# A sort of graph edges: the last two stages ahead of a layout change, taken half by half

**Profiler page.** One profiled execution on the slowest core, in us unless ns is written; L12 is line 12 of the kernel. 1 busy time (PEld: TensorE's weight loads), 2 busy tenths in 40 slices (PEclk: granted clock), 3 DMA queues, 4 the chain that ended last, 5 costly groups with the idle time before them and its releaser, 6 DMA issues.

```text
span 2327.5 us, 46498 instructions
## 1 busy us (share of the span) xinstructions
PE 1643.2 (71%) x16530; PEld 982.0 (42%) x16530; DVE 1975.3 (85%) x1656; ACT 1576.9 (68%) x2163; POOL 608.2 (26%) x297
## 2 busy tenths in 40 slices
PE   2432578888899999999956666765566765666663
PEld 1322258888555555555533222324222333323332
DVE  9788589999799999999971899981799991699995
ACT  1110058888687888788845788874888882888882
POOL 1000000000111111111100465650365660265551
PEclk7655789999899999999978799997899997799998
DMA  1000036655566666666610222210122210122220
GB/s 38 1 0 0 0 133 241 239 234 236 146 113 102 111 104 112 101 111 102 115 23 23 67 82 70 76 42 24 53 82 71 76 55 11 52 81 72 75 69 21
DMA packets 220497, 195.65 MB, mean 84 GB/s; under 512 B 103494, under 2 KB 184518, under 8 KB 220352
## 3 DMA queue, kind: packets, MB, share of 16 engines
q1 hardware_dynamic: 138352, 173.13, 23.2%
q0 software_dynamic: 82000, 20.49, 9.2%
HBM read 104.69 MB, written 88.85 MB: 83 GB/s over the span
## 4 chain that ended last, share of the span: by engine, by line
DVE 56%; issue 19%; PE 18%; ACT 3%; SPq 1%; DVEq 1%; DMA 0%; POOL 0%; ACTq 0%; POOLq 0%
DVE chosen L1419 24%; DVE wts L1253 6%; DVE hot L1213 6%; PE acc L682 6%; DVE key L1125 4%; DVE wts L1248 4%; DVE key L1126 3%; DVE cnt L1242 3%; PE acc L781 2%; PE acc L844 2%; PE acc L608 2%; PE acc L772 1%; PE acc L690 1%; ACT u_row L978 1%; PE acc L718 1%
## 5 line engine op out<-in xcount | busy, mean ns | idle before, releaser
L1419 DVE SCALAR_TENSOR_TENSOR chosen<-u_row,knee,acc 128x1664 f32<-128x1664 f32 (+1 forms) x450 | 807.5, 1875 | 19.4 <-ACT c_side L1042 15.4
L562 POOL TENSOR_TENSOR chosen<-chosen,c_side 128x1664 f32<-128x1664 f32 (+1 forms) x150 | 486.4, 3243 | 444.1 <-ACT chosen L1049 444.1
L844 PE MATMUL acc<-chosen,v_sb 128*32 128x384 f32 (+1 forms) x4800 | 450.0, 517 | 14.0 <-DVE chosen L1419 12.2
L535 POOL DMA_DIRECT2D counts<-cnt x125 | 110.7, 886 | 1062.7 <-DVE cnt L1242 803.6
L829 PE MATMUL acc<-ident,c 128*128 128x128 bf16 x1875 | 138.2, 227 | 275.0 <-DVE chosen L1419 245.5
L1046 ACT ACTIVATE chosen<-u_row,neg_knee 128x1664 f32<-128x1664 f32 (+1 forms) x150 | 244.4, 1629 | 100.2 <-PE acc L844 100.2
L1213 DVE TENSOR_TENSOR hot<-stair,vals 128x4096 bf16<-128x4096 bf16 x128 | 281.9, 2274 | 0.5 <-DVE hot L1204 0.5
L682 PE MATMUL acc<-hot 128*128 128x128 bf16 x4096 | 251.7, 220 | 32.1 <-DVE hot L1213 32.0
L829 PEld LDWEIGHTS acc<-ident,c 128*128 128x128 bf16 x1875 | 112.1, 102 | 379.4 <-DVE chosen L1419 346.7
L690 PE MATMUL acc<-qk_all 32*128 32x512 f32 x2000 | 248.9, 471 | 7.9 <-ACT wts L939 2.9
L682 PEld LDWEIGHTS acc<-hot 128*128 128x128 bf16 x4096 | 230.6, 98 | 53.3 <-ACT held L930 50.4
(11 more groups left out here) (195 smaller groups left out, 1674.7 us busy)
## 6 DMA issues: line engine op xcount, KB each, us to landing
snaps<-held SPq DMA_DIRECT2D x128, 512.0 KB, 3.3
r_in<-snaps SPq DMA_DIRECT2D x626, 64.0 KB, 2.1
c<-counts SPq DMA_DIRECT2D x75, 416.0 KB, 3.2
c<-counts SPq DMA_DIRECT2D x75, 384.0 KB, 3.1
counts<-cnt POOLq DMA_DIRECT2D x125, 160.0 KB, 3.5
out_dram<-chosen SPq DMA_DIRECT2D x1, 1152.0 KB
edge<-in_src_dram SPq DMA_DIRECT2D x1, 390.6 KB
edge<-in_dst_dram SPq DMA_DIRECT2D x1, 390.6 KB
```

The source lines that it names most:

```text
L562: nc.gpsimd.tensor_tensor(out_w, out_w, c_side[:, n % 2, 0:w], ALU.mult).then_inc(s_pooled, 1)
L844: last = nc.tensor.matmul(acc[HS * h:HS * h + HS, q, 0:w], h_sb[:, b, HS * h:HS * h + HS], chosen[:, (n * HEADS + h) % WS, q * w:(q + 1) * w],
L1419: nc.vector.scalar_tensor_tensor(chosen[:, (n * HEADS + h) % WS, 0:w], u_row[:, h, GFROM[c] * P:GFROM[c] * P + w], knee[:, b, h:h + 1], ps ...
```

**Timings so far.**

- Median of 3 runs: 2331.65 us (2328.85 to 2333.91)
- Profiled execution, own time: 2329.14 us
- Its span: 2327.5 us
- DVE busy: 1975.3 us (85%)
- PE busy: 1643.2 us (71%)
- ACT busy: 1576.9 us (68%)
- Chain that ended last: DVE 56%, issue 19%, PE 18%, ACT 3%

**Task.**

```python
def reference(x, src, dst, ...):
    edge_index = jnp.stack([src, dst])
    x = _layernorm(x + _L0_gnn_ref(x, qW, kW, vW, src, dst))   # attention along edges, segment sums by src
    x = _layernorm(x + _L1_gnn_ref(x, edge_index, W, att_src, att_dst, bias))   # three GAT layers
    return x
```

**Modification.** The last two stages ahead of a layout change (spans 2 and 1) are taken by halves of the free axis: both stages of the left half, then both of the right half, instead of the span-2 stage over the whole width and then the span-1 stage in halves. This holds for the last two lanes stages ahead of each `to_columns` (10 of them), and for the last two columns stages ahead of `to_lanes` where the level has at least three columns stages (`deep`, 7 of 9 changes). The count of operations for which TensorE waits ahead of each half is changed accordingly.

```diff
+        def deep(top):
+
+            return top >= 2
+
         def sorted_after(k, part):
...
-            ops = 2 + 2 * stages + 2
+            ops = 2 + 2 * stages + 4
...
             def to_columns(k):
                 buf, ops = sorted_after(k - 1, "lanes")
                 for half in range(2):
-                    pe.wait_ge(s_sort, ops - 2 + 2 * half)
+                    pe.wait_ge(s_sort, ops - 4 + 4 * half)
...
             def to_lanes(k):
                 buf, ops = sorted_after(k, "columns")
                 for half in range(2):
-                    pe.wait_ge(s_sort, ops - 2 + 2 * half)
+                    late = 4 if deep(k - LANE_LEVELS - 1) else 2
+                    pe.wait_ge(s_sort, ops - late + late * half)
...
+            def last_two():
+
+                nonlocal ops
+                dve.wait_ge(s_sort, ops)
+                for lo, hi in ((0, SF // 2), (SF // 2, SF)):
+                    a, b = key[:, now, lo:hi], key[:, 1 - now, lo:hi]
+                    exchange(a, a, b, 2, False)
+                    ops += 2
+                    dve.wait_ge(s_sort, ops)
+                    exchange(b, b, a, 1, False)
+                    ops += 2
+
             for k in range(1, LANE_LEVELS + 1):
-                for j in range(k - 1, -1, -1):
-                    stage(2 ** j, mirror=(j == k - 1), split=(k == LANE_LEVELS and j == 0))
+                for j in range(k - 1, 1 if k == LANE_LEVELS else -1, -1):
+                    stage(2 ** j, mirror=(j == k - 1))
+            last_two()
             for k in range(LANE_LEVELS + 1, LEVELS + 1):
                 top = k - LANE_LEVELS - 1
-                for j in range(top, -1, -1):
+                pair = deep(top) and k < LEVELS
+                for j in range(top, 1 if pair else -1, -1):
                     stage(2 ** j, move=2 * top if j == top else None, split=(j == top and halved(top)) or (j == 0 and k < LEVELS))
+                if pair:
+                    last_two()
                 if k < LEVELS:
-                    for j in range(LANE_LEVELS - 1, -1, -1):
-                        stage(2 ** j, move=2 * top + 1 if j == LANE_LEVELS - 1 else None, split=j in (0, LANE_LEVELS - 1))
+                    for j in range(LANE_LEVELS - 1, 1, -1):
+                        stage(2 ** j, move=2 * top + 1 if j == LANE_LEVELS - 1 else None, split=j == LANE_LEVELS - 1)
+                    last_two()
```

More of the change, by code:

```diff
@@ L350, in sorted_after @@
                 stages += top + 1
-                ops += 2 * (top + 1) + 2 * len({j for j in range(top + 1) if j == top and halved(top) or j == 0 and level < LEVELS})
+                ops += 2 * (top + 1) + 2 * len({j for j in range(top + 1) if j == top and halved(top) or level < LEVELS and (j == 0 or j == 1 and deep(top))})
                 if (level, part) != (k, "columns"):
                     stages += LANE_LEVELS
-                    ops += 2 * LANE_LEVELS + 4
+                    ops += 2 * LANE_LEVELS + 6
             return stages % 2, ops
```

**Estimate beforehand.** The prediction took the sort to be bound by one chain, DVE's exchanges and TensorE's moves to columns. Its terms, -5.2 us for moves to columns and +0.1 us for moves to lanes, gave about -5.1 us: 2326.5 us, range 2322 to 2330.5.

**Effect.** New time over old: 0.9981, so close to no change.

| | before | after |
|---|---|---|
| Median | 2331.62 us (2328.85 to 2334.8, 13 runs) | 2326.96 us (2325.43 to 2330.26, 13 runs) |
| Ratio, 95% interval | | 0.9981 [0.9972, 0.999] |
| Profiled execution, own time / span | 2329.14 / 2327.5 us | 2328.25 / 2326.6 us |
| Sort's end (start of the gaps operation) | 257.37 us | 253.70 us |
| Start of the stage that builds the counts (first memset of `hot`) | 308.69 us | 306.38 us |

The kernel became 4.7 us faster; by the interval of the ratio the gain is 2.3 to 6.5 us (0.0010 and 0.0028 of 2331.62). The two profiled executions differ by 0.9 us only: the one of before lies low and the one of after high among their runs, which spread by 5 to 6 us each. So the traces are compared here stage by stage and not by their ends.

The account below looks back on a forecast made before the run.

Parts of the forecast that it names:

- the line of 0.2%: Whole kernel: the gain was put close to this line (4.7 us), with much chance for no change.
- The step on the moves to columns: Sort, ten moves from lanes to columns: TensorE starts earlier, each gains 0.50 to 0.54 us, 5.0 to 5.4 us in ten.
- The step on the moves to lanes: Sort, seven of nine moves from columns to lanes: no gain, within 0.1 us each.
- one loss of 0.26 us: The move to lanes where TensorE was quicker (1.33 us for both halves): second block begins at 3.07 instead of 2.8 us.
- The strongest way to the other side: TensorE's clock stays low: seven moves to lanes lose 0.5 us each, ten others gain little; about 2333 us, no chance given.

**Why the prediction was right in its time and wrong in two of its terms.**

The forecast was 5.1 us less, 2326.5 us, with the gain near the line of 0.2%. The kernel took 2326.96 us, 0.19% less than before (by the interval 0.10 to 0.28%). That 4.7 us came so close to 5.1 is partly luck: in the trace the sort, to which the whole forecast belongs, gained 3.67 us.

**Main cause.** Ahead of each of the ten moves from lanes to columns, the left half of the keys is now ready earlier, as DVE does the second-to-last stage of the right half behind it: TensorE starts 1.61 instead of 2.14 us after the second-to-last stage began. It then works 3.78 us without a gap, as the right half, though later, is ready before TensorE is done with the left. Everything behind it in the move comes 0.53 us earlier. With this part of the change alone, the sort ended 4.87 us earlier and the kernel took 0.9978 [0.997, 0.9987] of its time; with only the stages ahead of the moves to lanes taken by halves the sort ended 0.91 us later and the time was 1.0003 [0.9994, 1.0012]. A delay of 30.2 us put behind the sort made the kernel 31.0 us slower (27.3 to 34.1), so the sort's end is on the path that sets the end, as the forecast had said, as far as this interval tells.

**The step on the moves to columns was right in mechanism**: 0.50 to 0.54 us each was forecast, and six of the nine that stand alone gave 0.53 to 0.56. The other three gave 0.24, 0.36 and 0.44, because in the kernel before TensorE had done these three moves in 3.48 to 3.69 us instead of 3.78, with a faster clock in a part of each, and took 3.78 in the changed kernel. The term was 5.0 to 5.4 us for ten; the nine gave 4.28, and the first one, with the move to lanes right behind it, 0.72.

**The step on the moves to lanes missed its size.** The forecast read the sort's chain of waits as DVE's exchanges and the moves to columns, with nothing else waited for; the moves to lanes hold 5.9% of the same chain. "None, within 0.1 us each", and one loss of 0.26 us, was the forecast; the sum took only +0.1 us, less than that one loss. Measured in the trace of the whole change: 0.07 to 0.09 us lost in five, 0.19 in one and 0.73 in one, 1.32 us in all. The reason that the forecast gave is there: TensorE's second block of four transposes waits 0.35 us for the right half, and TensorE is done 2.58 us after its start instead of 1.97, for a start 0.53 us earlier: 0.08 us lost. But 0.65 us of the largest loss is not the order of the halves: with the old order in this move and only the moves to columns changed, it lost 0.65 us too, because TensorE did the eight transposes in 1.97 instead of 1.33 us. Against that kernel the new order costs 0.74 us in all seven, 0.08 in six of them.

**What the sum left out is TensorE's clock.** The granted clock in the stretch of 93 to 98 us was 0.84 before and 0.50 after, and in the 11 us around sixteen 128x512 matmuls behind the sort 1.00 before and 0.84 after; they took 8.80 instead of 7.11 us. A granted clock of 0.50 is TensorE's 1.2 GHz level and 1.00 its 2.4 GHz level. In the sort TensorE works in bursts of about 1 to 4 us with pauses of up to 11 us, and which burst found the faster level was not the same in the traces of the two kernels, nor quite in two traces of the same sort code, whose ends lie 0.41 us apart. The Trainium skill, "TensorE: Matmul & The Clock Gate", section "Part 1: The HAM clock gate", describes the same two levels, the slow one as the default that activity releases, and says that the number of slow matmuls differs from run to run of one kernel. The traces agree on the levels (granted clock of 0.50 and of 1.00, and 1.97 and 1.33 us for the same eight transposes). In the profiled executions 3.67 us were left at the sort's end, 2.31 us when the counts began and 0.34 us at the last block of the first attention layer.

**The strongest way to the other side** was that the pause in the moves to lanes and a lower clock eat the gain, for about 2333 us. Both are in the traces, in part: 1.32 us lost in the moves to lanes, 0.6 us in the three moves to columns that had been quicker before, and 1.36 us behind the sort (52.68 instead of 51.32 us up to the counts). But the moves to lanes did not lose 0.5 us each, and TensorE's lower clock did not keep the moves to columns from their gain, since six of them had run at it before too (about 3.78 us in both kernels).

**What stays open.** The median gain, 4.7 us, is larger than the 2.3 us that the profiled pair has left at the start of the counts and the 0.9 us at its end. Over the 13 runs of each kernel the lowest time fell by 3.4 us and the highest by 4.5, which fits the sort's 3.67 better than the pair does. The interval, 2.3 to 6.5 us, goes no further, and executions of one kernel spread by 5 us and more; the sixteen matmuls behind the sort took 8.80 us in the traces of the three kernels whose sort ends earlier and in that of the delayed one, and 7.1 us in the two others, but each trace is one execution, and how often a kernel has which was not measured. So that the clock makes up the difference between the traced gain and the median is not shown.

**What to carry to other kernels.**

When one engine hands a tile to the next in halves, order the last stages depth first, so that the first half leaves early; but go only as deep as the second half is still ready when the receiver is done with the first. Here two stages fit under a 1.9 us block (half of TensorE's 3.78 us) and gained 0.53 us per move, a third stage gained nothing because TensorE then waited 0.18 us and lost its unbroken run (4.34 us for both halves instead of 3.78), and where the receiver's block was only about 1 us even two stages lost 0.08 us. Price each hand-over by its own receiver before applying one pattern to all.

**What the runs showed of the hardware.**

Two DVE operations of 128x256 f32 start 0.34 us apart when the second waits for nothing, and 0.45 us apart when it waits for the first (102.64 to 103.09 us), although each is recorded with 0.42 us: a wait on the operation just issued costs 0.11 us here. The Trainium skill, "VectorE: DVE Perf Modes", section "The DRAIN you can't avoid", reports for eight chained copies that a semaphore after each costs nothing extra. For these shapes the rows say otherwise, and the measurement decides.

The same instructions on TensorE took times up to 1.8 times apart by the granted clock alone: eight transposes 1.33 or 1.97 us, sixteen matmuls 7.11 or 8.80 us, six others 1.24 or 2.29 us. In this kernel of 2.3 ms a single such place moved a trace by up to 2.8 us, beside the effect of the change itself.
